# Loading the last stage's weights in four portions within the first stage

**Profile.** The page is one execution under the profiler, slowest core; times in us unless marked ns, Lnnn a source line. Parts: engine busy times, 40 slices in busy tenths (PEclk is TensorE's granted clock), DMA queues, the critical chain, the costliest instruction groups (busy, mean ns, idle before and its releaser), DMA issues.

```text
span 5312.2 us, 98782 instructions
## 1 busy us (share of the span) xinstructions
PE 3922.8 (74%) x30664; PEld 2690.9 (51%) x30664; DVE 2086.4 (39%) x6273; ACT 1651.1 (31%) x4403; POOL 2056.4 (39%) x2259
## 2 busy tenths in 40 slices
PE   8577777777777777777777777777777777777776
PEld 3355545545555545555455555555455555455555
DVE  6333433333343333333334333334333343333434
ACT  2123233323333333332332333323223333333322
POOL 2343444334344333433434443343443344334341
PEclk9778778877877777787787788778777788777877
DMA  5644444444444444444444444443444444444341
GB/s 199 214 137 121 122 130 131 119 129 125 120 126 131 131 120 124 136 124 128 126 120 122 133 131 123 124 132 116 132 132 122 120 135 132 121 124 136 114 131 55
DMA packets 359660, 684.08 MB, mean 129 GB/s; under 512 B 110069, under 2 KB 223584, under 8 KB 359634
## 3 DMA queue, kind: packets, MB, share of 16 engines
q0 software_dynamic: 159424, 522.25, 33.4%
q1 hardware_dynamic: 193998, 156.52, 10.3%
q10 hardware_dynamic: 6212, 5.00, 0.3%
HBM read 644.11 MB, written 39.38 MB: 129 GB/s over the span
## 4 chain that ended last, share of the span: by engine, by line
PE 57%; issue 18%; another core or an unknown queue 11%; DVE 6%; ACT 4%; DVEq 0%; ACTq 0%; DMA 0%; POOL 0%; POOLq 0%; PEldq 0%
PE pZ L1424 12%; PE pX L1458 10%; PE ring L1393 10%; PE ring L1458 6%; PE pS L1403 4%; PE ring L1431 3%; PE pS L1408 3%; PE pPT L1414 3%; PE ring L1383 2%; ACT FT L1215 1%; DVE nmx L903 1%; PE pX L1449 1%; PE ring L1465 1%; ACT e L1262 1%
## 5 line engine op out<-in xcount | busy, mean ns | idle before, releaser
L827 POOL DMA_INDIRECT F<-kv_rows,srci x1990 | 1933.4, 972 | 1181.1 <-issue 597.2
L1424 PE MATMUL pZ<-F,PT 128*32 128x192 f32 x9408 | 812.0, 377 | 556.4 <-issue 483.0
L1393 PE MATMUL ring<-ident,F 128*128 128x128 f32 x3954 | 818.0, 331 | 421.3 <-issue 337.8
L1215 ACT ACTIVATE FT<-ring 128x512 f32<-128x512 f32 (+1 forms) x1186 | 626.0, 529 | 1037.9 <-remote 576.8
L909 DVE COPY PT<-pPT 128x384 f32<-128x384 f32 x393 | 218.9, 557 | 1741.2 <-remote 940.1
L1424 PEld LDWEIGHTS pZ<-F,PT 128*32 128x32 f32 x9408 | 396.9, 122 | 980.2 <-issue 849.1
L836 POOL TENSOR_TENSOR rstd<-var,half 128x1 f32<-128x1 f32 x152 | 85.1, 560 | 1971.9 <-DVE var L960 1958.2
L1393 PEld LDWEIGHTS ring<-ident,F 128*128 128x128 f32 x3954 | 551.1, 169 | 562.4 <-issue 400.9
L1221 ACT ACTIVATE Pw<-pS,nMn 128x384 f32<-128x384 f32 x394 | 228.7, 580 | 1465.6 <-DVE nMn L904 1327.1
L903 DVE TENSOR_REDUCE nmx<-pS 128x1 f32<-128x384 f32 x394 | 219.4, 557 | 866.5 <-remote 747.2
L1403 PE MATMUL pS<-FT,qh 128*32 128x320 f32 x3152 | 343.4, 512 | 124.3 <-ACT FT L1215 69.6
(11 more groups left out here) (205 smaller groups left out, 5016.7 us busy)
## 6 DMA issues: line engine op xcount, KB each, us to landing
F<-in_edge_attrT SPq DMA_DIRECT2D x792, 80.0 KB
F<-kv_rows,srci POOLq DMA_INDIRECT x1990
F<-in_dst SPq DMA_DIRECT2D x792, 20.0 KB
raw<-in_src SPq DMA_DIRECT2D x808, 1.2 KB
kv_rows<-kvs SPq DMA_DIRECT2D x6, 1792.0 KB, 6.7
u_rows<-U SPq DMA_DIRECT2D x50, 132.0 KB
xb<-in_x SPq DMA_DIRECT2D x51, 128.0 KB
out_dram<-accb SPq DMA_DIRECT2D x51, 128.0 KB
```

Source lines behind the costliest of these rows:

```text
L827: pool.indirect_dma_start(out=F[s][:, t, DE:FP], out_offset=None, in_=kv_d, in_offset=bass.IndirectOffsetOnAxis(ap=idx, axis=0),).then_inc ...
L1215: act.activation(FT[j % 2][:, :, t0 * P:t1 * P], ring[n % 2][:, 0:KD * w].rearrange("p (k e) -> p k e", e=w), ACT.Copy).then_inc(ring_empt ...
L1393: m = pe.transpose(ring[n % 2][:, k * w + (t - t0) * P:k * w + (t - t0 + 1) * P], F[j][:, t, KAT + k * QW:KAT + k * QW + P], ident[:, :])
L1424: m = pe.matmul(pZ[r, 0:QW].rearrange("p (k c) -> p k c", c=VW), PT[:, t, r], own, start=(t == 0), stop=(t == KB - 1))
```

**Old kernel.**

| | before |
|---|---|
| time, median of 3 | 5316.99 us |
| profiled execution, its own time | 5313.92 us |
| its span in the trace | 5312.2 us |
| TensorE matmul busy | 3922.8 us (74%) |
| VectorE busy | 2086.4 us (39%) |
| GpSimd busy | 2056.4 us (39%) |
| ScalarE busy | 1651.1 us (31%) |
| ScalarE's DMA queue (q10) | 6212 packets, 5.00 MB |
| TensorE busy in 75 to 100 us | 25.00 us of 25.00, DMA share 0.68 |
| TensorE busy in 190 to 220 us | 1.96 us of 30.00, DMA share 1.07 |

**Task.**

```python
h = _layernorm(x)
q = h @ Wq.T + bq ; k = h @ Wk.T + bk ; v = h @ Wv.T + bv      # 8 heads of 32
e = edge_attr @ We.T
alpha = softmax over the edges of one dst of sum(q[dst] * (k[src] + e)) / sqrt(32)
out = segment_sum((v[src] + e) * alpha, dst)
x_r = h @ Wskip.T + bskip
beta = sigmoid([out, x_r, out - x_r] @ Wbeta.T)
g = _layernorm(h + beta * x_r + (1 - beta) * out) * ln1_g + ln1_b
x = x + _layernorm(g + gelu(g @ W1.T + b1) @ W2.T + b2) * ln2_g + ln2_b
# then, on layernorm(x): a shared MLP plus the two best of four small
# expert MLPs (eW1, eW2, eW3), weighted by a softmax of gates x @ gW + gb
x = x + shared + gated
```

**Modification.** The 26 transfers are no longer issued in the prologue. ScalarE issues them within the first stage, behind its evictions of steps 1 to 4, every fourth transfer of the list in each portion (7, 7, 6 and 6). The transfers, their destinations and the waits for them stay. The largest, `W1T` and `W2T` with 1024 KB each, fall into the third and the fourth portion.

```diff
@@ ScalarE, first stage, in the loop over the steps i @@
                             if i + 1 < N7:
                                 for j in range(W7):
                                     transposed(i + 1, j)
+                            if 1 <= i < 5:
+                                for dst, src in weights3[i - 1::4]:
+                                    act.dma_start(dst, src).then_inc(w3_landed, 16)
@@ ScalarE, prologue of the main loop @@
-                        for dst, src in weights3:
-                            act.dma_start(dst, src).then_inc(w3_landed, 16)
                         act.sem_inc(z_out, 1)
                         act.sem_inc(ge_ready, 2)
                         g3_out(0, 0, 1)
```

**Outcome.** Change in run time: +0.45%.

| | before | after |
|---|---|---|
| time, median (20 runs each) | 5312.68 us | 5338.83 us |
| range of the runs | 5297.43 to 5331.21 us | 5323.6 to 5348.98 us |
| ratio to before | | 1.0045, 95% interval 1.0033 to 1.0057 |
| profiled execution, its own time | 5313.92 us | 5347.29 us |
| its span in the trace | 5312.2 us | 5344.9 us |

The kernel became slower by 0.45% (its interval 0.33 to 0.57%), about 24 us; the two medians lie 26.15 us apart. The page after gives the same work: matmuls, packets and bytes of ScalarE's queue (q10) are unchanged.

The account below looks back on a forecast made before the run. ScalarE's issuing was taken to set the pace ahead of the main loop, with GpSimd's gathers the next bound. A gain of 24 us less 7 us in the first stage gave 17 us, near 5300 us, range 5284 to 5317.

Parts of the forecast that it names:

- The gain: Ahead of the main loop: with ScalarE free of the issues, 22 to 26 us come back, say 24.
- TensorE's 27.25 us of standing still: Ahead of the loop: TensorE, ring buffers full, waits for ScalarE until 219.15; without the issues it would go on near 192.
- when their data land: Before the loop: gathers are the next bound; the fifteenth, issued at 193.80, lands near 200, about when TensorE needs it.
- The price in the first stage: First stage: each portion's issues take about 4 us against 2.2 us of slack; four portions cost some 7 us together.
- The way to the other side: First stage: issues stall 8 us and more per portion, bounds' round trip delayed, 5335 us; slower by over 0.3%: 0.07.
- the loop would keep an early start: Main loop: the gain stays, since a group takes TensorE about 13 us, longer than five gathers at 1.25 us.

**Why the prediction was wrong.**

The forecast was 5300 us, a gain of 24 us before the loop less 7 us in the first stage. The kernel came out at 5338.83 us, slower by 0.45%: the first stage lost 24 us, and the stretch before the loop, from the first gather to the loop's first scores, gave back 0.6 us (62.80 before, 62.17 after). It gave back nothing because GpSimd's run of 33 gathers holds TensorE's results back for about as long as ScalarE's issues did.

**The gain was counted from one wait, and a second one stood behind it. This step failed, and it decides.** The forecast read TensorE's 27.25 us of standing still ahead of the loop as the price of ScalarE's issues, since the wait ended when ScalarE came free. In the kernel before, two things ended at about the same moment: ScalarE's issues at 218.3 us, and GpSimd's run of gathers, of which the 30th was issued at 212.66 and a few more up to 219.4. With ScalarE's issues away, its first eviction did come early, 7.4 us behind the first stage in place of 43.1, and the records of TensorE's first scores end 24.0 us behind the stage (223.3 us). But these scores reached VectorE at 247.28, after the gathers. Three runs separate the bounds. With the same transfers issued by SyncE, so that ScalarE issued nothing before the loop and the first stage wasn't hurt, the stretch still took 62.29 us. With GpSimd also stopped after 20 of its first 30 gathers, it took 43.83 us. With the gathers stopped and ScalarE's issues left in place, it took 54.02 us. So removing the issues alone could bring next to nothing.

**The gathers were taken into account only by when their data land.** The forecast asked when the groups' rows would be there (near 200 us for the third) and found TensorE free to use them. What the trace shows is that TensorE's completions come late while gathers run. In the trace after the change the signal of a group's last score matmul follows its record's end by 0.04 us in the median where no gather packet starts within 1 us (241 groups), and by 9.42 us where 60 or more do (126 groups). The place in the program alone doesn't make it: the loop's fourth scores of a block were followed with 0.03 us in the 22 blocks with few or no gather packets around them, and with 9.7 to 10.5 us in the 26 with many. The Trainium skill, "Perfetto Trace Analysis", section "Tensor Engine Instruction (MATMUL, LD_WEIGHTS)", says that the end of a matmul's record is an estimate and that the signal goes out when PSUM has acknowledged the writes. The 24 us between the first scores' records and VectorE's start agree with that: a TensorE which looks done need not be. Whether the matmuls themselves or only their completions are held, and whether by the forming of the gathers or by their data, wasn't separated.

**The price in the first stage was right in kind and wrong in size: 7 us forecast, 24 us measured.** Matching evictions of the two traces, the four portions cost 6.7, 7.4, 2.2 and 5.6 us, and a round trip of the edge bounds through DRAM between the third and the fourth another 2.9 us; that is 24.8, less 0.9 us by which this execution was ahead. Not all of the 2.9 need be the change's: with the first stage as it was and only the gathers held, that round trip took 1.5 us longer than in the kernel before. Two terms were too small. The issues were priced at 0.5 to 0.6 us each, from a quick one, and so a portion at 4 us; three of four took about 6 us (b1c 1.41, sb2c 1.70 us). And the forecast let TensorE go on at full speed behind its wait. After waits of 3.77, 4.25 and 3.54 us its granted clock fell to the lower of its two levels, 1.2 GHz, for a while, and the eight query products took 5.46, 5.46 and 4.45 us in place of 2.82 as behind the third portion, where the wait was 1.92 us and the clock stayed at 1.00. The Trainium skill, "TensorE: Matmul & The Clock Gate", Part 1, states that an idle array drops to half its clock; the rows of 0.54 and 0.52 agree.

**The cause of the price is shown.** With the transfers issued by SyncE in the same steps the stage ended at 176.42 us in place of 199.30, and with ScalarE issuing them one by one in the gaps between its evictions, on another chip, at 180.22 us. For all but a few microseconds it was neither the traffic nor the engine, but six or seven issues in a row ahead of evictions for which TensorE waits.

**The way to the other side was named, with 5335 us, but for another sum.** It had the issues stall for 8 us and more in each portion. A row of them took about 6 us, and the full loss came out because the 24 us of gain stayed away. That 5335 us lies near the measured time is luck.

**That the loop would keep an early start** was another step of the forecast, and no run shows it. With the gathers held and SyncE issuing the loop started 16.6 us earlier than without the hold, but in its first 107 us TensorE then got through 589 matmuls in place of 698, some 17 us of work, and the whole time fell from 5304.75 to 5297.43 us, with intervals that overlap.

**What to carry to other kernels.**

A wait that ends when an engine comes free is worth only the time to the next bound; look for what else ends within a few microseconds of it, here a run of gathers, and price the removal by that. Issuing DMAs is work on the issuing engine's own time line: ahead of an eviction on which a busy TensorE depends, a row of issues costs its whole length beyond the slack, and then the lower clock on top. Put such issues on an engine that waits anyway, or one by one into gaps that the timeline shows; here that avoided the loss and brought little more (0.22% less time than the kernel before, and none).

**What the runs showed of the hardware.**

While GpSimd's gathers run, TensorE's results can reach the other engines more than 20 us after their matmuls' records end (223.3 to 247.28 us), and they come through some 3.5 us after the last gather is issued (203.53 + 0.95 to 207.97 us with the run of gathers cut at 20; 242.67 + 0.95 to 247.28 with the whole run). In the first stage after the change, with a DMA share of 0.76 to 1.08 behind the portions, the signals of all 128 matmuls of the stage that send one came within 0.02 us of their records' ends.

A row of six or seven DMA issues by ScalarE took 4.4 to 6.4 us, with 0.34 to 1.74 us for one transfer. A wait of TensorE of 3.5 to 4.3 us cost 1.6 to 2.6 us beyond itself, through the lower clock of the eight products behind it (4.45 to 5.46 us against 2.82).
